# An expert's two chunks as one unit in neighbouring PSUM banks

### Which function is being tuned?

```python
gate_logits = xf @ Wg + bg
top_w, top_i = jax.lax.top_k(gate_logits, 2)
top_w = jax.nn.softmax(top_w, axis=-1)
w_dense = jnp.sum(jax.nn.one_hot(top_i, E) * top_w[..., None], axis=1)
for e in range(E):                       # E = 8, D = 64, H = 256
    h = jax.nn.gelu(xf @ W1[e] + b1[e], approximate=False)
    out = out + w_dense[:, e:e + 1] * (h @ W2[e] + b2[e])
```

### What was edited?

An expert's two chunks become one unit in a tensor of two neighbouring PSUM banks. Three such units take turns in six banks, where six single banks served by a list. The GELU stays two instructions per unit, since each chunk has its own bias; the high part and the low part are one instruction of 1024 columns each. Semaphores count units: GELU starts when both chunks' up products are done, the high part follows its own unit's GELU, and the down product of both chunks waits for one low part. Up products run two units ahead. VectorE makes the high part of three of eight units, before of five of sixteen chunks. As eight units don't divide into three turns, the loop's body is three quads, with three quads ahead of it and one behind it.

```diff
@@ -84,11 +84,11 @@
 ROUNDS = QUADS // 2
 RTILES = 2 * QUAD
 CHUNKS = 2 * E
-ZBANK = [0, 1, 2, 3, 4, 0, 1, 2, 3, 4, 5, 0, 1, 2, 3, 4]
-SPARE = 6
-BACK = [min(d for d in range(1, CHUNKS + 1) if ZBANK[e - d] == ZBANK[e]) for e in range(CHUNKS)]
-DVE_HIGH = [0, 3, 7, 11, 14]
-ACT_HIGH = [e for e in range(CHUNKS) if e not in DVE_HIGH]
+PAIRS = 3
+TURN = 3
+DVE_HIGH = [1, 4, 6]
+ACT_HIGH = [x for x in range(E) if x not in DVE_HIGH]
+PAIR = 2 * QTOK
 PART = 4
 PARTS = CHUNKS // PART
 XTOP = 2.0 ** 10
@@ -103,7 +103,8 @@
         def sem(name):
             return ctx.enter_context(nc.semaphore(name))
 
-        bank = [ctx.enter_context(nc.psum_tensor(f"bank{n}", [P, 512], F32)) for n in range(8)]
+        duo = [ctx.enter_context(nc.psum_tensor(f"duo{n}", [P, 1024], F32)) for n in range(4)]
+        bank = [duo[n // 2][:, n % 2 * 512:(n % 2 + 1) * 512] for n in range(8)]
 
 
         xs = sb("xs", [P, PADDED * CIN])
@@ -232,8 +233,8 @@
         assert at <= PADDED * CIN
 
         at = attention_at
-        ghi = again(SPARE * QTOK // 2).bitcast(F16)
-        glo = again(SPARE * QTOK // 2).bitcast(F16)
+        ghi = again(PAIRS * PAIR // 2).bitcast(F16)
+        glo = again(PAIRS * PAIR // 2).bitcast(F16)
         ycomb = again(QUAD * E * D)
         assert at <= best_at
 
@@ -327,8 +328,23 @@
 
         block = ctx.enter_context(nc.Block())
 
-        def gbuf(e):
-            return slice(ZBANK[e] * QTOK, (ZBANK[e] + 1) * QTOK)
+        def turn(x, r):
+
+            return (r * E + x) % PAIRS
+
+        def gbuf(x, r):
+            return slice(turn(x, r) * PAIR, (turn(x, r) + 1) * PAIR)
+
+        def quads(eng, body):
+
+            body(0, 0, True)
+            body(1, 1, False)
+            body(2, 2, False)
+            with eng.Fori(1, QUADS // TURN) as i:
+                for r in range(TURN):
+                    body(TURN * i + r, r, False)
+            for j in range(QUADS // TURN * TURN, QUADS):
+                body(j, j % TURN, False)
 
         def alone(eng, semaphore, value):
 
...
@@ -596,22 +610,25 @@
             act.wait_ge(c_dve, 3)
             act.activation(egap, den, ACT.Gelu)
 
-            def gelu_of(j, e):
-                act.wait_ge(z_done, j * CHUNKS + e + 1)
-                z = bank[ZBANK[e]][:, :]
-                act.activation(z, z, ACT.Gelu, scale=cols["isz"], bias=eb1[:, e:e + 1]).then_inc(z_act, 1)
-
-            def gelu_high(j, e):
-                act.wait_ge(z_act, j * CHUNKS + e + 1)
-                act.wait_ge(y_prod, CHUNKS + j * CHUNKS + e - BACK[e] + 1)
-                act.activation(ghi[:, gbuf(e)], bank[ZBANK[e]][:, :], ACT.Copy, scale=cols["sg"]).then_inc(g_hi, 1)
-
-            with act.Fori(0, QUADS) as j:
-                for e in range(CHUNKS):
-                    gelu_of(j, e)
-                    if e - 1 in ACT_HIGH:
-                        gelu_high(j, e - 1)
-                gelu_high(j, CHUNKS - 1)
+            def gelu_of(j, x, r):
+                act.wait_ge(z_done, j * E + x + 1)
+                for h in range(2):
+                    z = duo[turn(x, r)][:, h * QTOK:(h + 1) * QTOK]
+                    ins = act.activation(z, z, ACT.Gelu, scale=cols["isz"], bias=eb1[:, 2 * x + h:2 * x + h + 1])
+                ins.then_inc(z_act, 1)
+
+            def gelu_high(j, x, r):
+                act.wait_ge(z_act, j * E + x + 1)
+                act.wait_ge(y_prod, PAIRS + j * E + x - PAIRS + 1)
+                act.activation(ghi[:, gbuf(x, r)], duo[turn(x, r)][:, :], ACT.Copy, scale=cols["sg"]).then_inc(g_hi, 1)
+
+            def body(j, r, first):
+                for x in range(E):
+                    gelu_of(j, x, r)
+                    if x in ACT_HIGH:
+                        gelu_high(j, x, r)
+
+            quads(act, body)
 
         @block.vector
         def _(v):
@@ -629,8 +646,7 @@
             v.memset(w0b[:, :], 0.0).then_inc(s_asplit, 1)
             v.sem_inc(d_dve, 2)
             v.sem_inc(d_pool, PARTS)
-            v.sem_inc(g_lo, CHUNKS)
-            v.sem_inc(y_prod, CHUNKS)
+            v.sem_inc(y_prod, PAIRS)
             v.sem_inc(b_h, 2)
             v.sem_inc(b_h2c, 2)
             v.sem_inc(b_gl, 2)
@@ -1002,39 +1018,37 @@
             step(v.tensor_scalar(wds, wd, c["isy"], None, ALU.mult))
 
 
-            def gelu_low(j, e):
-                z = bank[ZBANK[e]][:, :]
-                if e in DVE_HIGH:
-                    n = j * CHUNKS + e
-                    v.wait_ge(y_prod, CHUNKS + n - BACK[e] + 1)
+            def gelu_low(j, x, r):
+                n = j * E + x
+                z = duo[turn(x, r)][:, :]
+                if x in DVE_HIGH:
+                    v.wait_ge(y_prod, PAIRS + n - PAIRS + 1)
                     v.wait_ge(z_act, n + 1)
-                    v.tensor_scalar(ghi[:, gbuf(e)], z, c["sg"], None, ALU.mult).then_inc(g_dvehi, 1)
-                    v.wait_ge(g_dvehi, j * len(DVE_HIGH) + DVE_HIGH.index(e) + 1)
+                    v.tensor_scalar(ghi[:, gbuf(x, r)], z, c["sg"], None, ALU.mult).then_inc(g_dvehi, 1)
+                    v.wait_ge(g_dvehi, j * len(DVE_HIGH) + DVE_HIGH.index(x) + 1)
                 else:
-                    v.wait_ge(g_hi, j * len(ACT_HIGH) + ACT_HIGH.index(e) + 1)
-                v.scalar_tensor_tensor(glo[:, gbuf(e)], z, c["sg"], ghi[:, gbuf(e)], ALU.mult, ALU.subtract)\
+                    v.wait_ge(g_hi, j * len(ACT_HIGH) + ACT_HIGH.index(x) + 1)
+                v.scalar_tensor_tensor(glo[:, gbuf(x, r)], z, c["sg"], ghi[:, gbuf(x, r)], ALU.mult, ALU.subtract)\
                  .then_inc(g_lo, 1)
 
             def weigh(j, k):
 
-                v.wait_ge(y_prod, CHUNKS + j * CHUNKS + (k + 1) * PART)
+                v.wait_ge(y_prod, PAIRS + j * E + (k + 1) * PART // 2)
                 v.wait_ge(d_pool, j * PARTS + (k if k > 0 else PARTS))
                 dst = ycomb[:, k * QTOK:(k + 1) * QTOK].rearrange("p (t e d) -> p t e d", t=QUAD, e=2)
                 src = bank[6 + k % 2][:, :].rearrange("p (t e d) -> p t e d", t=QUAD, e=2)
                 w = wds[:, bass.ds(j * QUAD * E, QUAD * E)].rearrange("p (t e) -> p t e", e=E)[:, :, 2 * k:2 * k + 2]
                 v.tensor_tensor(dst, src, w.unsqueeze(3).broadcast_to([P, QUAD, 2, D]), ALU.mult).then_inc(d_dve, 1)
 
-            def body(j, behind):
-                for e in range(CHUNKS):
-                    gelu_low(j, e)
-                    if behind and e == 1:
+            def body(j, r, first):
+                for x in range(E):
+                    gelu_low(j, x, r)
+                    if x == 0 and not first:
                         weigh(j - 1, PARTS - 1)
-                    if e in (5, 9, 13):
-                        weigh(j, e // PART - 1)
-
-            body(0, behind=False)
-            with v.Fori(1, QUADS) as j:
-                body(j, behind=True)
+                    if x in (2, 4, 6):
+                        weigh(j, x // 2 - 1)
+
+            quads(v, body)
             weigh(QUADS - 1, PARTS - 1)
 
         @block.tensor
@@ -1193,48 +1207,52 @@
             pe.wait_ge(b_x2l, QUADS)
             pe.wait_ge(b_top, 2 * ROUNDS)
 
-            def z_product(j, e):
-
-                for w in (w1hi, w1lo):
-                    mm = pe.matmul(bank[ZBANK[e]][:, :], w[:, e * P:(e + 1) * P], xn2t[:, bass.ds(j * QTOK, QTOK)],
-                                   start=(w is w1hi), stop=(w is w1lo))
+            def z_product(j, x, r):
+
+                for h in range(2):
+                    e = 2 * x + h
+                    for w in (w1hi, w1lo):
+                        mm = pe.matmul(duo[turn(x, r)][:, h * QTOK:(h + 1) * QTOK], w[:, e * P:(e + 1) * P],
+                                       xn2t[:, bass.ds(j * QTOK, QTOK)], start=(w is w1hi), stop=(w is w1lo))
                 mm.then_inc(z_done, 1)
 
-            def y_product(j, e):
-
-                pe.wait_ge(g_lo, CHUNKS + j * CHUNKS + e + 1)
-                part, expert = e // PART, e // 2 % 2
-                if e % PART == 0:
+            def y_product(j, x, r):
+
+                pe.wait_ge(g_lo, j * E + x + 1)
+                part, expert = x // 2, x % 2
+                if expert == 0:
                     pe.wait_ge(d_dve, j * PARTS + part + 1)
-                if e % PART == 0:
-                    pe.matmul(bank[6 + part % 2][:, :].rearrange("p (t d) -> p t d", t=QUAD), pick,
+                if expert == 0:
+                    pe.matmul(bank[6 + part % 2].rearrange("p (t d) -> p t d", t=QUAD), pick,
                               b2m[:, part * 2 * D:(part + 1) * 2 * D].unsqueeze(1).broadcast_to([P, QUAD, 2 * D]),
                               start=True, stop=False, skip_group_check=True)
-                for t in range(QUAD):
-                    at = (2 * t + expert) * D
-                    b0 = ZBANK[e] * QTOK + t * TILE
-                    for g, w in ((ghi, w2hi), (ghi, w2lo), (glo, w2hi)):
-                        mm = pe.matmul(bank[6 + part % 2][:, at:at + D], g[:, b0:b0 + TILE],
```

(61 more changed lines are left out.)

### Where does the old version spend its time?

The page is one execution under the profiler, slowest core; times in us unless marked ns, Lnnn a source line. Parts: engine busy times, 40 slices in busy tenths (PEclk is TensorE's granted clock), DMA queues, the critical chain, the costliest instruction groups (busy, mean ns, idle before and its releaser), DMA issues.

```text
span 2898.1 us, 98198 instructions
## 1 busy us (share of the span) xinstructions
PE 2719.8 (94%) x29467; PEld 2221.3 (77%) x29467; DVE 2690.6 (93%) x5357; ACT 2528.4 (87%) x6069; POOL 1931.4 (67%) x2168
## 2 busy tenths in 40 slices
PE   1999999999999999999999999999999968978887
PEld 1888888888888888888888888888888847764444
DVE  7999999999999999999999999999999976559998
ACT  1999999999999999999999999999999932129998
POOL 0878787878888888878787878788888830002332
PEclk9999999999999999999999999999999965559999
DMA  6000000000000000000000000000000000000000
GB/s 140 10 10 10 10 10 10 9 10 10 10 10 10 10 10 10 10 10 10 10 10 10 10 10 9 10 10 10 10 10 10 10 2 0 0 0 6 7 7 10
DMA packets 150247, 34.48 MB, mean 12 GB/s; under 512 B 147833, under 2 KB 148345, under 8 KB 150101
## 3 DMA queue, kind: packets, MB, share of 16 engines
q1 hardware_dynamic: 148933, 33.64, 5.9%
q10 hardware_dynamic: 1296, 0.63, 0.1%
HBM read 9.81 MB, written 2.10 MB: 4 GB/s over the span
## 4 chain that ended last, share of the span: by engine, by line
PE 83%; issue 8%; DVE 4%; POOL 3%; SPq 1%; DMA 1%; ACT 0%; POOLq 0%; DVEq 0%; ACTq 0%
PE bank L1062 39%; PE bank L1078 27%; PE bank L1050 10%; POOL xs L477 2%; PE bank L1044 1%; PE bank L1168 1%; PE bank L1151 1%; PE bank L1156 1%; PE bank L1161 1%; DMA xcur<-xs 1%; DVE xs L888 1%; PE bank L1147 1%; SPq L365 0%; POOL xs L484 0%; POOL xs L486 0%
## 5 line engine op out<-in xcount | busy, mean ns | idle before, releaser
L418 POOL TENSOR_TENSOR ptlo<-pt,pthi 128x375 f16<-128x375 f32 x1640 | 1459.8, 901 | 464.8 <-ACT pthi L516 464.7
L1062 PE MATMUL bank<-ablk,h0hi 125*128 125x150 f16 (+1 forms) x9840 | 1292.5, 239 | 0.9 <-DVE h0lo L754 0.9
L1062 PE MATMUL bank<-ablk,h0lo 125*128 125x150 f16 (+1 forms) x4920 | 1127.6, 239 | 0.0
L754 DVE SCALAR_TENSOR_TENSOR h0lo<-bank,h0hi 125x384 f16<-125x384 f32 x1640 | 906.0, 553 | 63.3 <-ACT h0hi L511 7.7
L516 ACT ACTIVATE pt<-bank 128x375 f32<-128x375 f32 x1640 | 802.8, 490 | 74.0 <-PE bank L1062 3.4
L1062 PEld LDWEIGHTS bank<-ablk,h0hi 125*128 125x128 f16 x9840 | 839.0, 97 | 3.3 <-DVE h0lo L754 1.2
L511 ACT ACTIVATE h0hi<-bank 125x384 f16<-125x384 f32 x1640 | 829.3, 506 | 11.2 <-PE bank L1050 11.1
L516 ACT ACTIVATE pthi<-bank 128x375 f16<-128x375 f32 x1640 | 800.3, 488 | 0.0
L766 DVE SCALAR_TENSOR_TENSOR q<-bank,col,abar 128x375 f32<-128x375 f32 x1230 | 738.6, 600 | 1.1 <-PE bank L1078 0.9
L1050 PEld LDWEIGHTS bank<-w0b,yt 72*128 72x128 f16 x4920 | 400.1, 99 | 225.9 <-DMA yt<-ylo 67.3
L777 DVE TENSOR_REDUCE hbar<-q 128x750 f32 (+1 forms) x615 | 568.2, 924 | 0.2
(11 more groups left out here) (204 smaller groups left out, 2230.5 us busy)
## 6 DMA issues: line engine op xcount, KB each, us to landing
yt<-yhi SPq DMA_DIRECT2D x816, 8.8 KB
yt<-ylo SPq DMA_DIRECT2D x816, 8.8 KB
xs<-in_x SPq DMA_DIRECT2D x20, 360.4 KB, 18.2
xcur<-xs SPq DMA_DIRECT2D x205, 35.2 KB, 2.2
out<-xs SPq DMA_DIRECT2D x16, 128.0 KB, 2.0
ew<-in_ew SPq DMA_DIRECT2D x3, 512.0 KB
bn1row<-in_bn1t ACTq DMA_DIRECT2D x1, 320.0 KB, 5.2
bn2row<-in_bn2t ACTq DMA_DIRECT2D x1, 160.0 KB, 7.5
```

Source lines behind the costliest of these rows:

```text
L418: pool.tensor_tensor(ptlo[:, s % PBUF, :], pt[:, s % PBUF, :], pthi[:, s % PBUF, :], ALU.subtract)\
L754: v.scalar_tensor_tensor(h0lo[:, s % HBUF, :], bank[s % 2][0:BLOCK, 0:BLOCKS * C], 0.0, h0hi[:, s % HBUF, :], ALU.max, ALU.subtract).then_ ...
L1062: mm = pe.matmul(bank[2 + s % 2][:, c0:c0 + width], h[:, s % HBUF, b * C:(b + 1) * C], a[0:BLOCK, ABASE[b]:ABASE[b] + width], start=first, ...
```

### What were the times without the change?

| what | value |
|---|---|
| time, median of 3 runs | 2899.66 us (2899.45 to 2900.66) |
| profiled execution: time / span | 2899.95 us / 2898.1 us |
| stretch 2700 to 2750 us: busy PE / DVE / ACT / POOL | 41.07 / 47.69 / 48.96 / 14.96 us of 50 |
| granted TensorE clock in that stretch | 1.00 |
| first GELU of the stage starts at | 2603.29 us |
| weighting of four chunks (VectorE, 128x512), from its start to the next instruction's | 0.60 us |
| up product of a chunk (two matmuls, 512 columns) | 0.60 us |
| ScalarE from PSUM, mean of one of 375 / 512 columns | 488 / 584 ns |
| VectorE reduction, mean of one of 375 / 750 columns | 534 / 924 ns |

### What was predicted before the run?

The prediction took hand-overs among three units in flight to bound the expert stage: 17.2 us per quad, 0.5 less, gives 8 us over sixteen quads, less about 2 for fill and drain. It expected 2893.5 us, between 2878 and 2907.

### Did it help?

Run time stayed within half a per cent, down by 0.14%.

The changed kernel takes 2896.2 us (median of 20 runs, 2892.92 to 2900.12), the kernel before 2900.46 us beside it (median of 20): a ratio of 0.9986, with a 95% interval of 0.9979 to 0.9992. It is faster, by about 4 us or 0.14%. The profiled execution of the changed kernel took 2892.92 us with a span of 2891.1 us, and is the shortest of its twenty. A second profile of the same kernel, taken later, is of a longer execution (2899.74 us).

The account below looks back on a forecast made before the run.

Parts of the forecast that it names:

- The quad is bound by a chain of hand-overs through three units, not by an engine's work: Expert stage: with only three units in flight, handed on when both chunks are done, not all 0.9 us saved per engine arrives.
- about 16.0 us of ScalarE: Expert stage, changed kernel: ScalarE's work per quad with wide high parts, forecast as 0.9 us less than before.
- VectorE's 16.9: Expert stage, kernel before: VectorE's work per quad in us, from high parts, low parts and four weightings.
- Such a chain takes 17.2 us: Expert stage: one quad followed through units 0, 1, 4 and 7 sums to 17.2 us, 0.5 less than before.
- the eight terms: Pieces of one quad's chain, in us: 2.52, 1.20, 0.60, 2.65, 1.77, 4.09, 1.99 and 2.37.
- The wide high part on ScalarE: Expert stage: one 1024-column high part estimated at 0.93 us, using a slope of 0.70 ns per element.
- A wider fill and drain take back about 2 us: Start and end of the expert stage: larger units cost about 2 of the 8 us gained over sixteen quads.
- the 0.2% to which the prediction gave a chance of 0.25: Whole kernel: the changed time stays within 0.2% of the time before, chance 0.25.
- the larger gain to which it gave 0.50: Whole kernel: the changed kernel is faster, beyond the 0.2% band, chance 0.50.

### Why the prediction came out as it did

**The main cause.** The merged instructions shorten the quad by 0.93 us, and what else the change does lengthens it by 0.75 us, so 0.18 us per quad are left. Both sizes are from one run that kept the units and split the merged instructions into halves again: it has 18.45 us a quad, against 17.52 of the changed kernel and 17.70 of the kernel before, and took 2913.5 us. The 0.75 is all that differs between that kernel and the one before: whole units handed from engine to engine, the high parts' new order, and VectorE making those of six chunks of sixteen, before of five. A large piece is named by another run: with GELU started after the first chunk's up product, not after both, and nothing else changed, the quad fell from 17.52 to 16.98 us and the time to 2887.43 us. So 0.54 us per quad is lost in one kind of hand-over, measured with the merged instructions in place; the rest was not taken apart. Over 14 quads the 0.18 us make 2.5 us. The first quad, from the first GELU to its last add, adds 2.5 to 3.3 us, at least half of what the stage gains; 1.44 us of that are TensorE's clock, by one profiled execution (below).

**"The quad is bound by a chain of hand-overs through three units, not by an engine's work": right.** The prediction followed one chain through units 0, 1, 4 and 7, and the trace after has that chain, step by step, each quad. The engines are not full, as it forecast: ScalarE waits 0.36 and 0.59 us, VectorE 1.08 us in every quad. Its "about 16.0 us of ScalarE" per quad is a slip: its own terms, sixteen GELUs of 0.66 and five high parts of 0.93, make 15.2. The trace has about 16.6 (17.52 less the waits of 0.36 and 0.59), since a unit's own high part starts 1.44 us after its two GELUs begin, not 1.32, and takes 1.01. VectorE's 16.9 before the change adds up to 17.0. The forecast does not rest on these sums but on the chain.

**"Such a chain takes 17.2 us": the step that failed, by 0.3 us.** It measured 17.52. Five of the eight terms came out to the hundredth. Three were too short: GELU and high part of unit 0 at 2.52 measured 2.59; unit 4's GELU, high and low part at 4.09 measured 4.26; unit 7's GELU and high part at 2.37 measured 2.46. The wide high part on ScalarE was taken as 0.93 us and takes 1.01, since 512 more columns cost 0.86 ns each (1.01 less 0.57 us) and not the 0.70 taken from two sizes of other instructions; the starts of VectorE after a pair of GELUs and of TensorE after the low part of unit 4 were taken too close. A third of a microsecond out of 17.2 is small, but the forecast gain was only 0.5, so two thirds of it went: 14 quads brought 2.5 us, not 7.

**"A wider fill and drain take back about 2 us": wrong in sign.** The first quad is 2.5 to 3.3 us shorter (24.89 and 25.66 us in two profiled executions of the changed kernel, 28.14 in one of the kernel before), and the last one between 0.1 shorter and 0.5 longer. In the kernel before, TensorE starts the stage with ten matmuls on end, then waits 2.92 us; the granted clock is still at 0.50 (1.2 GHz) at its first down product and rises at about 2613 us. The changed kernel starts with twelve on end, 5.27 us of work, and the clock is 1.00 (2.4 GHz) before the first down product. With two matmuls added at that place in the kernel before, the clock was full at the first down product too, and the first quad fell to 26.70 us, 1.44 us less. That is of one execution; the time of that kernel, 2899.73 us against 2900.56, does not show it above the spread. What else shortens the first quad is open. The Trainium skill, TensorE: Matmul & The Clock Gate, What's actually happening, says that how many matmuls run at the lower rate differs between runs of one kernel. The traces agree: in one execution of the changed kernel the clock rose and stayed, in the other it rose, and was back at 0.50 from 2614 to 2616 us.

**The predicted time, 2893.5 us, against 2896.2.** The direction was right and the size near, but that is luck in good part: two errors offset one another, quads that gained a third of what was forecast, and a start that gained where it was forecast to lose. The gain of 0.14% lies within the 0.2% to which the prediction gave a chance of 0.25, not in the larger gain to which it gave 0.50. The stage is 4.6 to 5.9 us shorter in the two profiled executions; the difference of the medians is 4.3 us.

### What carries over to other kernels?

Merging two instructions into one saved 0.12 to 0.15 us at each place here, but whoever merges the signals as well makes each consumer wait for twice the work; on a chain with three units in flight that cost a good part of the saving. Merge instructions and keep the signals as fine as the consumers can use: here GELU still ran chunk by chunk, and waiting by chunk was worth twice what the whole change brought (8.8 us against 4.3). Before counting a saving per engine, follow one unit through all engines until its buffer comes round, and count the length of that cycle.

### What was not expected of the hardware?

With two more matmuls ahead of a wait (twelve on end, not ten), TensorE's clock was at 2.4 GHz behind it and a chunk took 0.79 us; without them it stayed at 1.2 GHz for another five microseconds, and a chunk took 1.50 us. All five profiles with twelve on end (two of the changed kernel, two of its variants, and the kernel before with two more) have the clock at 1.00 at the first down product; of ten on end there is one profile, so how regularly the clock rises late after ten stays open. The lines of the clock in the kernel before (stretch, its length, TensorE's busy time, granted clock, DMA):

```profile
2608.00:2609.00 1.00, 0.91 (x11) 0.50 0.00 0
...
2613.00:2614.00 1.00, 1.00 (x16) 0.89 0.00 0
```

and in the changed kernel:

```profile
2604.00:2605.00 1.00, 0.83 (x2) 0.65 0.00 0
2605.00:2606.00 1.00, 0.00 (x0) 1.00 0.00 0
```

Merging two ScalarE instructions into one over two neighbouring PSUM banks saves less than their durations suggest. ScalarE's pair of 512 columns takes 1.16 us to the next start and one of 1024 columns 1.01, so 0.15 us are saved. The Trainium skill, ScalarE: Activation LUTs, Rules for kernel authors, budgets 0.3 us per instruction plus 0.83 ns per element; by it a merge would save 0.3 us, an estimate. The traces have half of that: instructions on end overlap there (one of 1024 columns is 1.11 us long, and the next starts 1.01 us after its start), so that part of what an instruction costs by itself is already hidden.
